# Row maxima transposed later in their period, and carried to the query rows by two transfers of two rows

## The diff under test

TensorE now does job N after the weighted product of the period's first unit instead of before the scores of its second, VectorE copies its result at the end of the period, and the order of the ring's turns follows. The two float16 parts lie in mcut with the half of the partitions outermost, so that the two parts of one half are neighbours after the transpose; one transfer then writes two query rows (32 rows of mcutT) where two transfers wrote one row each. The wait for the transfers counts two instead of four.

```diff
--- before.py
+++ after.py
@@ -209,7 +209,8 @@
     def period_uses(p, carry, nxt):
 
         first, second = (sum([pair_uses(g, f) for g, f in fills_of(u, nxt)], []) for u in (2 * p, 2 * p + 1))
-        return first + [job for job in place_jobs(carry, nxt)[p] if job[0] not in NO_BANK] + second
+        jobs = [job for job in place_jobs(carry, nxt)[p] if job[0] not in NO_BANK]
+        return first + [job for job in jobs if job[0] != "N"] + second + [job for job in jobs if job[0] == "N"]
 
 
     EARLY_JOBS = {1: ("V", 0), 2: ("V", 1)}
@@ -262,7 +263,7 @@
         mdiag = sb("mdiag", [P, GH * RT])
         mfull = sb("mfull", [P, GH * RT])
         mrow = sb("mrow", [P, GH * RT])
-        mcut = sb("mcut", [P, NSHIFT, GH * RT], F16)
+        mcut = sb("mcut", [P, 2, NSHIFT, HP * RT], F16)
         mcutT = sb("mcutT", [P, P], F16)
         wmax = sb("wmax", [P, 1])
         wpow = sb("wpow", [P, 1])
@@ -462,11 +463,10 @@
             def shift(g):
 
                 sp.wait_ge(mcutT_ready, n(mcutT_ready))
-                for i in range(NSHIFT):
-                    for par in range(2):
-                        r, c = HALF * par + KROWS + i, GH * RT * i + HP * RT * par
-                        sp.dma_start(qs[g][r:r + 1, :, :].rearrange("p h (t n) -> p (h t) n", n=P),
-                                     mcutT[c:c + HP * RT, :]).then_inc(shift_ready, 16)
+                for par in range(2):
+                    r, c = HALF * par + KROWS, NSHIFT * HP * RT * par
+                    sp.dma_start(qs[g][r:r + NSHIFT, :, :].rearrange("p h (t n) -> p (h t) n", n=P),
+                                 mcutT[c:c + NSHIFT * HP * RT, :]).then_inc(shift_ready, 16)
 
             def x2_out(r0, t):
 
@@ -886,9 +886,10 @@
                 own()
                 nc.vector.tensor_tensor(mrow[:, :], mdiag[:, :], mfull[:, :], ALU.max)
                 own()
-                nc.vector.tensor_scalar(mcut[:, 0, :], mrow[:, :], -1.0 / STEP, None, ALU.mult)
+                by_half = mrow[:, :].rearrange("p (e q) -> p e q", e=2)
+                nc.vector.tensor_scalar(mcut[:, :, 0, :], by_half, -1.0 / STEP, None, ALU.mult)
                 own()
-                nc.vector.scalar_tensor_tensor(out=mcut[:, 1, :], in0=mrow[:, :], scalar=-1.0 / STEP, in1=mcut[:, 0, :],
+                nc.vector.scalar_tensor_tensor(out=mcut[:, :, 1, :], in0=by_half, scalar=-1.0 / STEP, in1=mcut[:, :, 0, :],
                                                op0=ALU.mult, op1=ALU.subtract).then_inc(mcut_ready, 1)
 
             def n_part(group):
@@ -1102,7 +1103,8 @@
                 for p in range(NP):
                     fill_parts(2 * p)
                     for job in jobs[p]:
-                        job_part(job)
+                        if job[0] != "N":
+                            job_part(job)
                     fill_parts(2 * p + 1)
                     for job in jobs[p]:
                         if job[0] == "R":
@@ -1120,6 +1122,9 @@
                                                 float(j), lut_sb[:, j:j + 1], ALU.is_equal,
                                                 ALU.mult).then_inc(picked_ready, 1)
                         step += 1
+                    for job in jobs[p]:
+                        if job[0] == "N":
+                            job_part(job)
                 if not nxt:
                     banks.turns = TAIL_TURNS
                     for i, job in enumerate(TAIL):
@@ -1228,7 +1233,7 @@
             def transpose_maxima(group):
                 m = take("N", group)
                 pe.wait_ge(mcut_ready, n(mcut_ready))
-                nc.tensor.transpose(m[0:HALF, 0:P // 2].bitcast(F16), mcut[:, :, :].rearrange("p a c -> p (a c)"),
+                nc.tensor.transpose(m[0:HALF, 0:P // 2].bitcast(F16), mcut[:, :, :, :].rearrange("p e i q -> p (e i q)"),
                                     identh[:, :]).then_inc(misc_dve, 1)
 
             def scores(g, l, u):
@@ -1237,7 +1242,7 @@
                 w = width(l)
                 q0 = (qc + 1) * QC - w
                 if l == 0:
-                    pe.wait_ge(shift_ready, n(shift_ready, 2 * NSHIFT * 16))
+                    pe.wait_ge(shift_ready, n(shift_ready, 2 * 16))
                 if is_diag(l):
                     for i, table in enumerate((later_a, later_b)):
                         for par in range(2):
```

## What the kernel has to compute

```python
qkv = layernorm(x) @ w_qkv + b_qkv
q, k, v = split(qkv); q = rmsnorm(q, q_ln_w); k = rmsnorm(k, k_ln_w)
scores = einsum('bhqd,bhkd->bhqk', q, k) * 0.25      # causal mask
probs = softmax(scores)
x = x + (einsum('bhqk,bhkd->bhqd', probs, v) @ w_out + b_out)
h = layernorm(x)
x = x + (silu(h @ lut[gate_idx].T) * (h @ lut[up_idx].T)) @ lut[down_idx].T
```

## Baseline

| | before |
|---|---|
| median of three runs | 868.4 us |
| the profiled execution | 874.92 us, span 873.1 us |
| TensorE (PE) busy | 742.2 us, 85% |
| VectorE (DVE) busy | 733.2 us, 84% |
| ScalarE (ACT) busy | 526.7 us, 60% |
| chain that ended last, by engine | DVE 39%, PE 36%, ACT 14%, DMA 4% |

### Its profile

One profiled execution on the slowest core, in us unless ns is written; L12 is line 12 of the kernel. 1 busy time (PEld: TensorE's weight loads), 2 busy tenths in 40 slices (PEclk: granted clock), 3 DMA queues, 4 the chain that ended last, 5 costly groups with the idle time before them and its releaser, 6 DMA issues.

```text
span 873.1 us, 19926 instructions
## 1 busy us (share of the span) xinstructions
PE 742.2 (85%) x7366; PEld 426.1 (49%) x7366; DVE 733.2 (84%) x2198; ACT 526.7 (60%) x1054; POOL 244.6 (28%) x246
## 2 busy tenths in 40 slices
PE   3755888878989888898988888988888999999998
PEld 2522544434555443355544435643355665656665
DVE  7788889998988999899899999889963688777775
ACT  2621687877667878776787887788995222121211
POOL 5510354444443545434454543100000000000000
PEclk9955899998989999899999999999999999999999
DMA  6253001023140012314001231400011101111100
GB/s 206 59 145 89 1 3 50 26 63 86 57 116 2 26 51 62 86 51 122 3 25 50 58 82 60 123 2 3 2 38 61 31 32 37 48 49 48 49 26 24
DMA packets 53627, 46.94 MB, mean 54 GB/s; under 512 B 7734, under 2 KB 47257, under 8 KB 53532
## 3 DMA queue, kind: packets, MB, share of 16 engines
q1 hardware_dynamic: 51532, 43.37, 17.7%
q10 hardware_dynamic: 2000, 2.31, 0.8%
HBM read 28.61 MB, written 16.78 MB: 52 GB/s over the span
## 4 chain that ended last, share of the span: by engine, by line
DVE 39%; PE 36%; ACT 14%; DMA 4%; issue 3%; SPq 1%; ACTq 1%; DVEq 0%; POOL 0%; POOLq 0%
DVE maxj L877 11%; ACT probs L762 10%; DVE mfull L881 9%; PE sc L1333 7%; PE ov L1419 6%; PE mx L1474 4%; PE mx L1198 4%; DVE picked L1119 4%; PE sc L1250 3%; PE mx L1223 3%; PE mx L1333 2%; DMA xin<-in_L_attn_x_dram 2%; DVE xnT L1025 2%; PE sc L1245 2%; DVE hhi L1025 2%
## 5 line engine op out<-in xcount | busy, mean ns | idle before, releaser
L762 ACT ACTIVATE probs<-sc,escale 128x512 f32<-128x512 f32 (+1 forms) x640 | 379.6, 650 | 74.5 <-PE sc L1250 64.3
L626 POOL TENSOR_TENSOR wlook<-wlook,picked 128x484 f32<-128x484 f32 x144 | 178.0, 1243 | 256.4 <-DVE picked L1119 255.9
L877 DVE CUSTOM_DVE_ANT_0 maxj<-mx,causal 128x128 bf16<-128x128 f32 (+3 forms) x512 | 219.3, 485 | 13.5 <-PE mx L1223 11.8
L881 DVE TENSOR_REDUCE mfull<-mx 128x1 f32<-128x512 f32 x256 | 162.8, 682 | 25.2 <-PE mx L1223 24.9
L1419 PE MATMUL ov<-probs,vaug 128*32 128x256 f32 (+1 forms) x2560 | 163.4, 374 | 0.0
L1223 PE MATMUL mx<-ks,qs 48*128 48x512 f16 (+3 forms) x768 | 118.7, 346 | 47.9 <-DVE mfull L881 20.5
L1250 PE MATMUL sc<-qs,ks 50*128 50x256 f16 (+1 forms) x1280 | 119.9, 266 | 28.0 <-ACT probs L762 27.3
L1419 PEld LDWEIGHTS ov<-probs,vaug 128*32 128x32 f32 x2560 | 68.0, 111 | 71.0 <-issue 43.5
L571 POOL TENSOR_TENSOR rstd<-var,minus_half 128x4 f32<-128x4 f32 (+1 forms) x12 | 15.4, 1284 | 290.7 <-DVE var L817 290.7
L716 ACT ACTIVATE probs<-sc,gate_scale 128x512 f32<-128x512 f32 x40 | 27.5, 687 | 111.9 <-PE sc L1333 81.2
L1250 PEld LDWEIGHTS sc<-qs,ks 50*128 50x128 f16 x1280 | 47.8, 96 | 85.1 <-ACT probs L762 66.2
(11 more groups left out here) (156 smaller groups left out, 1226.0 us busy)
## 6 DMA issues: line engine op xcount, KB each, us to landing
parts_scratch<-parts SPq DMA_DIRECT2D x16, 512.0 KB, 3.2
qs<-parts_scratch SPq DMA_DIRECT2D x90, 64.0 KB, 2.3
ks<-parts_scratch SPq DMA_DIRECT2D x90, 64.0 KB, 2.3
xres<-in_L_attn_x_dram SPq DMA_DIRECT2D x32, 128.0 KB, 2.2
x_scratch<-x2t SPq DMA_DIRECT2D x32, 128.0 KB, 1.7
xin<-x_scratch SPq DMA_DIRECT2D x8, 512.0 KB, 4.1
out_dram<-x2t SPq DMA_DIRECT2D x32, 128.0 KB, 1.8
xin<-in_L_attn_x_dram SPq DMA_DIRECT2D x3, 1024.0 KB, 6.8
```

The source lines that it names most:

```text
L626: nc.gpsimd.tensor_tensor(w, w, picked[:, step % 2, 0:LW], ALU.add).then_inc(picked_free, 1)
L762: nc.scalar.activation(probs[:, u % NPROBS, par * HP:(par + 1) * HP, 0:w], sc_bank(u, par)[:, :, 0:w], ACT.Exp, scale=escale[:, 0:1]).then ...
L877: last = nc.vector.tensor_tensor_reduce(out=maxj[:, k, col:col + w], in0=src, in1=causal[:, BANK - w:], scale=1.0, scalar=LEAST, op0=ALU.a ...
L881: last = nc.vector.reduce_max(mfull[:, at], src, AX_X)
```

## Timing with the edit

The kernel now needs 0.55% less time.

The changed kernel took 864.6 us in the median of 5 runs (863.87 to 865.67), against 868.4 us before; the ratio is 0.9945, 95% interval 0.9921 to 0.997. In a second series, 12 runs beside 21 of before, it took 864.88 us (before 868.22 us, ratio 0.9959, 0.9939 to 0.998). It is faster by 0.4 to 0.55%.

A forecast was written before the change was run, and what follows sets the result against it. VectorE and TensorE were taken to share the limit in the attention stage. Wait (1 to 1.5 us), clock (1) and start (0.5) sum to 2.5 to 3 us, from 868.4 to 866.0 us, 8 in 10 between 861.5 and 870.0.

The forecast's parts named there:

- only gaps could be won: Attention stage: VectorE is busy 3.86 and 3.98 us of two 4 us stretches and its work stays the same.
- a wait that was worth far less: TensorE's wait for the cut maxima at the transposes inside the bodies: 1 to 1.5 us of 4.1 us come back.
- a clock that was not tied to it: First two bodies, granted clock 0.57 after that wait: a shorter gap may keep it, 1.1 us per body, half counted: 1 us.
- a start that brought more: At the kernel's start the rows were on the path once, with a 0.9 us wait; two issues replacing four gain 0.5 us.
- a start 2 us later was covered: Transfers issued from 194.92, next group's first scores at 202.31: starting 2 us later, with 1.2 less issue, leaves rows early.
- The strongest way to slower: Late transpose holds up TensorE or VectorE at the period's end, 0.5 us at each of 15 places: about 874 us.

## Review

### Why the prediction was right

The forecast was 866.0 us with a range of 861.5 to 870.0, and 864.6 came. Right were the direction, the small size, and that only gaps could be won. The terms of the sum were not right one by one: it counted 1 to 1.5 us for a wait that was worth far less, 1 us for a clock that was not tied to it, 0.5 us for a start that brought more, and nothing for what made the larger part of the gain. That the number came so near is luck. (The terms add to 2.5 to 3 us, which gives 865.4 to 865.9; the forecast of 866.0 is that, rounded up.)

A body is the attention of one batch, in 40 periods; in periods 7, 17, 27 and 37 TensorE transposes the row maxima, which VectorE has just cut into two float16 parts ("the cut"), and transfers carry them to the queries as extra rows. The distances below are those from one cut to the next, 10 periods on.

**The main cause.** The gain of 3.3 to 3.8 us has two parts. The larger comes from the late place of the transposes, the smaller from the two transfers. Two transfers alone, with the transposes in their old place, took 866.8 us, 1.6 us less than before. With them, putting the transposes late in periods 7, 17 and 37 takes another 3.8 us off (862.96 us), and the intervals of the two ratios lie apart (0.9913 to 0.996 against 0.9967 to 0.9997). With that of period 27 late as well it was 864.88 us; the intervals overlap, but the traces show what is given back, below. Late transposes with four transfers took 875.65 us. So the late place pays only together with the two transfers: it moves the start of the rows' way later, by 1.6 us in period 27, and the shorter queue makes room for that.

**How a late transpose gains.** The prediction counted the wait of up to 0.98 us for the cut maxima (4.1 us over 8, of which 1 to 1.5 was to come back), and that was the wrong quantity. Removing it gained 0.1 us: the distance from period 26 to 36 at full clock was 31.79 us with the wait and 31.68 without. There VectorE sets the pace (busy for 3.86 and 4.00 us of two stretches of 4), and it did the same work in either order. Two of the gains came where nothing waited for the maxima, in periods 7 and 17. In period 17 the transpose stood between the fills (the raw scores of the next group) and a projection that ScalarE waits for. Timeline of before:

```profile
156.46 0.19 DVE L887 TENSOR_TENSOR mrow<-mdiag,mfull 128x32 f32<-128x32 f32 x1
...
158.18 0.24 PE L1231 MATMUL mx<-identh,mcut 128*64 128x128 f16 x1
158.40 0.58 PE L1198 MATMUL mx<-wqh,xTh 128*128 128x512 f32 x1
...
160.18 0.59 ACT L657 COPY qkraw<-mx 128x512 f32<-128x512 f32 x1 [0.78 <-PE mx L1198]
```

And after the change:

```profile
155.19 0.19 DVE L887 TENSOR_TENSOR mrow<-mdiag,mfull 128x32 f32<-128x32 f32 x1
...
156.95 0.58 PE L1203 MATMUL mx<-wqh,xTh 128*128 128x512 f32 x1
...
158.74 0.58 ACT L657 COPY qkraw<-mx 128x512 f32<-128x512 f32 x1 [0.61 <-PE mx L1203]
...
159.74 0.24 PE L1236 MATMUL mx<-identh,mcut 128*64 128x128 f16 x1
```

From the cut to ScalarE's copy it is 3.72 us before and 3.55 after; ScalarE's idle time falls from 0.78 to 0.61. These 0.17 us are nearly the whole gain of that stretch (36.06 to 35.87 us), and the same is gained in every stretch with a period 7 or 17 in the first three bodies, some 1.1 us in all. From period 36 into the last body another 0.6 us is gained; then 0.28 us is lost in each of two stretches of the last body, for which the runs name no reason. From period 36 to the next body's period 6 a stretch free of low clock took 41.68 us with early transposes and 41.25, 41.16, 40.77 and 40.22 with late ones; that is the largest single gain, but its size is not settled, since the four differ among themselves, and no run shows its mechanism. It is also where the clock falls most often: in 7 of 8 such stretches with the transpose of period 37 early, and in 4 of 8 with it late, over the eight profiled executions. With low clock in it, such a stretch took 41.94 to 44.65 us. Whether the late place lowers the chance, or so few stretches only look so, is open.

**The rows were not early.** The prediction took from the trace that the first scores of the next group came 7.4 us after the transfers were issued, and concluded that a start 2 us later was covered. This step failed. The 7.4 us were read in a stretch at a granted clock of 0.57, half speed for most of it. The same trace has the same place at full clock, in the third body:

```profile
507.24 2.82 SPq L468 DMA_DIRECT2D qs<-mcutT  x4
...
511.97 0.23 PE L1245 MATMUL sc<-later_a,key_rows 64*128 64x128 bf16 x2 [0.41 <-ACT probs L762]
```

There it is 4.7 us. With the change the issue began 4.0 us after the cut instead of 2.4. In the first body, at full clock, it began at 195.03 and the first scores came at 197.82: TensorE waited 0.7 us for the rows in period 29 of each of the first three bodies and 1.5 us in the last. In the first three it cost nothing visible (31.66 us against 31.79), as VectorE sets the pace there. In the last body VectorE is less busy (25.1 of 26.8 us against 35.7 of 36 in the third body, before), and there the stretch from the last cut to the end grew from 245.3 to 246.6 us. With the transpose of period 27 early again it was 245.6 us, nothing waited for the rows, and that kernel had the lowest median.

**The clock.** The prediction saw low clock behind the wait of period 27 in two of three bodies and counted half of 1.1 us per body. Each such stretch cost 2.3 us (34.1 against 31.8), so the size was low: the 1.1 us were read in 4 us, and the low clock lasted some 7. But the event was not tied to the wait. With the wait in place and two transfers it did not occur in three bodies, and with the wait filled by four matmuls the time moved by less than its uncertainty (ratio 0.9995). What the change does have is a higher mean clock: 0.970 over 17 runs, 0.967 over 51 runs of before. Within those 51 runs, 0.001 of mean clock goes with 0.6 us, by a straight line through them; three thousandths are about 2 us, and at the same mean clock of 0.970 the line through the runs of before gives 866.6 us against 864.5 for the change. This is an estimate of a split of the gain, about half and half, not a proof that the clock is a cause in its own right: fewer gaps in TensorE's work and a higher clock come together. With late transposes and four transfers TensorE stood up to 2.7 us for the rows, and the mean clock was 0.953 to 0.965. The Trainium skill (TensorE: Matmul & The Clock Gate, part 1, The HAM clock gate) says that the state follows TensorE's activity and that the moment of the change varies from run to run of the same kernel. On the second the runs agree: mean clocks of one kernel spread from 0.961 to 0.970. On the first they agree in part: the clock fell right behind 2.49 us in which TensorE stood, but behind a wait of 0.97 us it fell in one execution and not in another, and behind 2.72 us it stayed. What decides in which execution period 27 loses its clock stays open.

**The start.** For the start, where the first scores waited 0.9 us for the rows, the prediction counted 0.5 us; two transfers alone brought 1.6 us, with an interval of 0.3 to 2.9 us (the ratio 0.9967 to 0.9997 of 868.4). The stretch from the first cut of the maxima to that of period 6 was 36.2 to 38.2 us in the five profiles with two transfers and 38.8 to 40.1 in the three with four. The clock differs there too: behind the first cut the granted clock was at half for the first 16 us in all three with four transfers, and rose within 8 us in all five with two, though it fell again later in each. How much of the 1.6 us is the wait and how much the clock, no run separates. The Trainium skill (DMA: Bandwidth & Descriptors, Anatomy of one DMA) puts most of a small transfer's time into a fixed part, for transfers that GpSimd issues. The trace agrees for those of SyncE: with twice the rows in a transfer, the wait for them ended 2.1 us after the second issue had begun (195.03 plus half of 1.28, to 197.8), against a median of 1.8 us from issue to landing for one row before.

The strongest way to slower that the prediction named, waits at the end of the period in 15 places, did not occur: VectorE waited for a late transpose nowhere inside the bodies, and TensorE's waits for a bank ahead of it came to 1.6 us over 3.

### What to carry to other kernels

Read slack in a stretch at full clock: a consumer that comes late only because TensorE runs at half speed is no margin. A small job is dear where another engine waits for what stands behind it, whether or not the job itself waits: moving a transpose of 0.24 us behind the hand-over gained 0.17 to 0.19 us each time, while removing a wait of 1 us in a stretch where VectorE sets the pace gained 0.1. In the last body, though, the same move lost 0.28 us each time, so it has to be measured place by place. And compare the mean clock of the profiled execution with that of the timed runs before differences between two profiles are explained.

### What the runs showed of the hardware that was not expected

One kernel's executions differ in their mean granted clock, and with it in time: 51 runs of before span 0.961 to 0.970 and 864.8 to 872.8 us. Four issues of one-row transfers took 2.40 us in most places, but 3.25 us in period 27 of the first body when they came late, and two issues of two rows took 1.28 us: an issue took about 0.6 us whether it carried 4 or 8 KB. At half clock, 16 small matmuls (the product of probabilities and values) took 1.94 us instead of 1.07, and a stretch of some 7 us at low clock cost 2.3 us, not half of 7. That VectorE sets part of the pace there is the likely reason, but no run tests it.
